# Second FFN: expert outputs scattered to token rows and loaded plainly, instead of stored by slot and gathered

**Trace summary.** One profiled execution on the slowest core, in us unless ns is written; L12 is line 12 of the kernel. 1 busy time (PEld: TensorE's weight loads), 2 busy tenths in 40 slices (PEclk: granted clock), 3 DMA queues, 4 the chain that ended last, 5 costly groups with the idle time before them and its releaser, 6 DMA issues.

```text
span 676.3 us, 11079 instructions
## 1 busy us (share of the span) xinstructions
PE 621.8 (92%) x3712; PEld 510.0 (75%) x3712; DVE 491.8 (73%) x1050; ACT 405.7 (60%) x830; POOL 295.0 (44%) x296
## 2 busy tenths in 40 slices
PE   7658669999999999999999999999999998899994
PEld 2346444545576788888888999999989988789983
DVE  5999999999976655546447766667759784685464
ACT  4785665556126644545457787777867768654441
POOL 1356520000334334345437556765645688540404
PEclk9688988999999999999999999999999999999998
DMA  7687854766644353444318623223200113254744
GB/s 198 200 278 236 276 189 131 200 209 200 166 123 150 105 186 119 156 154 158 125 47 271 229 90 133 92 79 115 74 32 32 56 63 86 79 173 158 218 140 126
DMA packets 58135, 98.90 MB, mean 146 GB/s; under 512 B 7000, under 2 KB 26976, under 8 KB 58080
## 3 DMA queue, kind: packets, MB, share of 16 engines
q1 hardware_dynamic: 56544, 94.00, 43.6%
q0 software_dynamic: 1536, 4.20, 1.9%
HBM read 78.51 MB, written 19.66 MB: 145 GB/s over the span
## 4 chain that ended last, share of the span: by engine, by line
PE 73%; DVE 14%; ACT 6%; issue 4%; POOL 1%; DMA 1%; POOLq 0%; DVEq 0%; SPq 0%; ACTq 0%
PE bank L99 17%; PE bank L100 16%; PE bank L101 16%; PE bank L640 6%; DVE state L1506 4%; PE bank L855 3%; PE bank L651 3%; PE bank L943 3%; PE bank L547 3%; PE bank L907 1%; DVE u_sb L1432 1%; DVE read_out L1516 1%; ACT bank L1054 1%; ACT probs L1303 1%; DVE head_out_lo L1423 1%
## 5 line engine op out<-in xcount | busy, mean ns | idle before, releaser
L2110 POOL TENSOR_TENSOR w_lo<-w_raw,w_hi 128x768 fp32r<-128x768 f32 (+1 forms) x70 | 112.4, 1607 | 172.5 <-ACT w_hi L1018 169.7
L99 PE MATMUL bank<-xt_hi,w_hi 128*128 128x512 f32 x224 | 91.0, 406 | 0.3 <-DVE hidden_lo L1423 0.3
L100 PE MATMUL bank<-xt_lo,w_hi 128*128 128x512 f32 x224 | 88.3, 394 | 0.0
L101 PE MATMUL bank<-xt_hi,w_lo 128*128 128x512 f32 x224 | 88.3, 394 | 0.0
L1018 ACT ACTIVATE w_hi<-w_raw 128x768 fp32r<-128x768 f32 (+1 forms) x70 | 52.1, 745 | 55.9 <-PE bank L101 45.0
L1303 ACT ACTIVATE probs<-scores,row_min 128x256 f32<-128x256 f32 x128 | 63.8, 501 | 17.5 <-DVE row_min L1924 17.5
L2217 POOL TENSOR_TENSOR probs<-probs,row_scale 128x512 f32<-128x512 f32 x64 | 66.6, 1041 | 5.0
L1924 DVE CUSTOM_DVE_ANT_0 scores<-bank,mask_bias 128x256 f32<-128x256 f32 x128 | 48.8, 420 | 17.3 <-PE bank L101 17.2
L547 PEld LDWEIGHTS bank<-identity,read_out 128*128 128x128 f32 x272 | 35.3, 156 | 30.0 <-DVE read_out L1516 15.0
L1018 ACT ACTIVATE probs_t_hi<-bank 128x512 fp32r<-128x512 f32 x64 | 38.2, 597 | 32.6 <-PE bank L855 32.3
L547 PE MATMUL bank<-identity,read_out 128*128 128x128 f32 x272 | 40.9, 302 | 13.3 <-DVE read_out L1516 10.8
(11 more groups left out here) (256 smaller groups left out, 1849.9 us busy)
## 6 DMA issues: line engine op xcount, KB each, us to landing
w_raw<-in_ffn_w SPq DMA_DIRECT2D x38, 384.0 KB, 3.3
b_rows<-bc_scratch SPq DMA_DIRECT2D x32, 256.0 KB, 4.8
c_rows<-bc_scratch SPq DMA_DIRECT2D x32, 256.0 KB, 4.2
w_raw<-fold_scratch SPq DMA_DIRECT2D x32, 256.0 KB, 2.7
experts<-in_ffn_w SPq DMA_DIRECT2D x16, 384.0 KB, 4.2
route_bc<-route_scratch SPq DMA_DIRECT2D x31, 192.0 KB, 3.4
slots_scratch<-nothing SPq DMA_DIRECT2D x2, 2944.0 KB, 13.1
slots_in<-slots_scratch SPq DMA_DIRECT2D x22, 256.0 KB, 2.8
```

The lines of the kernel that those rows point to most:

```text
L99: e.matmul(out, w_hi, m_hi, start=first, stop=False)
L100: e.matmul(out, w_hi, m_lo, start=False, stop=False)
L101: return e.matmul(out, w_lo, m_hi, start=False, stop=last)
L2110: e.tensor_tensor(lo[:, 0:n], w_raw[(p - WHOLE) % RAW][:, 0:n], hi[:, 0:n].bitcast(F32), ALU.subtract).then_inc(sem("w_lo"), 1)
```

**Starting point.**

| | before |
|---|---|
| time, median of 3 runs | 677.65 us (674.0 to 679.3) |
| the profiled execution's own time | 678.04 us |
| its span in the profile | 676.3 us |
| busy: PE, DVE, ACT, POOL | 621.8, 491.8, 405.7, 295.0 us |
| from 600 to 620 us: PE, DVE, ACT, POOL busy | 20.00, 11.61, 9.01, 6.75 us |
| from 658 to 677 us: PE, DVE, ACT, POOL busy | 8.48, 7.41, 2.54, 7.68 us |
| `slots_out` copies (rounds 0 to 23) | from 582.8 to 657.8 us |
| software DMA queue | 1536 packets, 4.20 MB |

**Computes.**

```python
def _L1_ffn_ref(x, centroids, gate_bias, wg_s, wu_s, wd_s, wg, wu, wd):   # x: 4 x 256 tokens, width 256
    shared = _swiglu(x, wg_s, wu_s, wd_s) * RATIO
    affinity = jax.nn.sigmoid(jnp.einsum('bsh,eh->bse', x, centroids))
    biased = affinity + gate_bias
    _, top_idx = jax.lax.top_k(biased, K)                                  # K = 2 of E = 16
    top_aff = jnp.take_along_axis(affinity, top_idx, axis=-1)
    weights = top_aff / (top_aff.sum(-1, keepdims=True) + EPS)
    mask = (jax.nn.one_hot(top_idx, E, dtype=x.dtype) * weights[..., None]).sum(-2)
    routed = jnp.zeros_like(x)
    for e in range(E):
        routed = routed + mask[..., e:e + 1] * _swiglu(x, wg[e], wu[e], wd[e])
    return shared + routed
...
x = x + _L1_ffn_ref(_layernorm(x, axis=-1), ...)
```

**Modification.** A row of the slots is now 258 numbers: x in the middle and one number at each side, which says to which row of `back_dram` the slot's output goes. GpSimd writes these numbers once into both sides of `x_norm` (an iota); a scatter for the first choice takes the row with the right side, one for the second the row with the left side, so that the other side stays zero. VectorE takes the larger of the two sides and of the slot's own number, so that unused slots go to rows that nobody reads. The outputs of every block are then scattered by these row numbers, by one indirect transfer of 128 rows for each block, into `back_dram`, where rows 23 * 128 and up are the 2 x 512 token rows. `back` is one tile and is loaded by SyncE with a plain transfer of 512 KB for each choice. There are six `slots_out` buffers instead of three. Some semaphores are merged, and the last additions stand in another order.

```diff
+ROW = WIDTH + 2
+OUTS = 6
...
-        x_norm = place("x_norm", [P, HC, WIDTH])
+        x_norm = place("x_norm", [P, HC, ROW])
...
-        back = [place(f"back{i}", [P, WIDTH]) for i in range(TOP1 * HC)]
+        back = place("back", [P, TOP1 * HC, WIDTH])
...
-        outs_dram = [nc.dram_tensor(f"outs_scratch{h}", (BLOCKS * P, WIDTH), F32).ap() for h in range(HALVES)]
+        slots_dram = [nc.dram_tensor(f"slots_scratch{h}", (BLOCKS * P, ROW), F32).ap() for h in range(HALVES)]
+        back_dram = [nc.dram_tensor(f"back_scratch{h}", (BLOCKS * P + TOP1 * HT, WIDTH), F32).ap() for h in range(HALVES)]
...
+        def outs_left(r):
+            return f"outs_sent{r % OUTS}", 16 * sum(blocks_in(n) for n in range(r % OUTS, r, OUTS))
...
# ScalarE, keep_slots(r)
-                at.wait_ge(f"outs_stored{r % 3}", 16 * (r // 3))
-                copy(slots_out[r % 3][:, 0:n, :].rearrange("p j w -> p (j w)"),
+                at.wait_ge(*outs_left(r))
+                copy(slots_out[r % OUTS][:, 0:n, :].rearrange("p j w -> p (j w)"),
                               bank[out_bank(r)][:, 0:n * WIDTH], "slots_out")
...
# VectorE, called once in every round for the round after it
+            def find_rows(r):
+
+                if r < ROUNDS:
+                    first, n = 2 * (r % PAIRS), blocks_in(r)
+                    at.wait_ge(f"ld_slots{r % 3}", 16 * (r // 3 + 1))
+                    at.wait_ge("row_of_slot", r)
+                    own.step(e.tensor_tensor(row_found[:, 0:n], slots_in[r % 3][:, 0:n, 0],
+                                             slots_in[r % 3][:, 0:n, ROW - 1], ALU.max))
+                    own.settle()
+                    at.wait_ge("consts", 20)
+                    e.tensor_tensor(row_of_slot[:, r, 0:n], row_found[:, 0:n], slot_numbers[:, first:first + n],
+                                    ALU.max).then_inc(sem("row_of_slot"), 1)
...
             for r in range(1, ROUNDS + 2):
...
                 copy_hid(r - 1)
+                find_rows(r + 1)
...
-                if PAIRS + 7 <= r <= PAIRS + 10:
-                    add_routed(0, range(2 * (r - PAIRS - 7), 2 * (r - PAIRS - 6)))
+                if PAIRS + 8 <= r <= PAIRS + 11:
+                    add_routed(0, range(2 * (r - PAIRS - 8), 2 * (r - PAIRS - 7)))
...
             add_routed(1, range(HC))
-            add_acc(9, 0)
-            add_acc(9, 1)
-            add_routed(1, range(HC, TOP1 * HC))
+            for pair in range(HC // 2):
+                add_routed(1, range(HC + 2 * pair, HC + 2 * pair + 2))
+                add_acc(9, pair)
...
# GpSimd
+                side = slice(0, ROW - 1) if m else slice(1, ROW)
+                e.indirect_dma_start(slots_dram[h].rearrange("n w -> (n w)").unsqueeze(1),
+                                     bass.IndirectOffsetOnAxis(slot_of_token[h][:, m, j:j + 1], 0),
+                                     x_norm[:, j, side], None).then_inc(sem(f"scattered{h}"), 16)
+
+            def scatter_outs(r):
+
+                at.wait_ge("slots_out", r + 1)
+                at.wait_ge("row_of_slot", r + 1)
+                for j in range(blocks_in(r)):
+                    e.indirect_dma_start(back_dram[r // PAIRS], bass.IndirectOffsetOnAxis(row_of_slot[:, r, j:j + 1], 0),
+                                         slots_out[r % OUTS][:, j, :], None).then_inc(sem(f"outs_sent{r % OUTS}"), 16)
...
+            for r in range(5):
+                scatter_outs(r)
             for i in range(TOP1 * HC):
                 scatter_x(1, i)
-            gather_outs(0)
-            gather_outs(1)
+            for r in range(5, ROUNDS):
+                scatter_outs(r)
...
# SyncE
                 at.wait_ge(f"scattered{r // PAIRS}", 16 * TOP1 * HC)
                 at.wait_ge("slots_turn", r - 2)
+                at.wait_ge("row_of_slot", r - 2)
...
+            def load_back(h, m):
+
+                at.wait_ge("routed", h * TOP1 * HC)
+                last = (h + 1) * PAIRS - m
+                for r in range(last - OUTS, last):
+                    at.wait_ge(*outs_left(r + OUTS))
+                first = BLOCKS * P + m * HT
+                load(back[:, m * HC:(m + 1) * HC, :],
+                     back_dram[h][first:first + HT, :].rearrange("(j p) w -> p j w", p=P), f"back{m}")
...
                 load_slots(r + 3)
-                store_slots(r - 2)
+                if r == PAIRS + 5:
+                    load_back(0, 1)
+                    load_back(0, 0)
+            load_back(1, 1)
+            load_back(1, 0)
```

More of the change, by code:

```diff
@@ L244, in build @@
         top[0] = region_of["xt_whole"]
-        nothing = place("nothing", [P, WIDTH])
+        nothing = place("nothing", [P, ROW])
         every = place("every", [P, P])
@@ L262, in build @@
         sel_sums = place("sel_sums", [P, HC, E1])
+        slot_numbers = place("slot_numbers", [P, BLOCKS])
         assert top[0] <= region_of["small_sb"]
         top[0] = attention_end
-        slots_in = [place(f"slots_in{i}", [P, 2, WIDTH]) for i in range(3)]
+        slots_in = [place(f"slots_in{i}", [P, 2, ROW]) for i in range(3)]
+        row_of_slot = place("row_of_slot", [P, ROUNDS, 2], I32)
+        row_found = place("row_found", [P, 2])
         assert top[0] <= region_of["experts"]
@@ L277, in build @@
         slots_lo = [place(f"slots_lo{i}", [P, WH, 2 * P], F32R) for i in range(2)]
-        back = [place(f"back{i}", [P, WIDTH]) for i in range(TOP1 * HC)]
+        back = place("back", [P, TOP1 * HC, WIDTH])
+        after = top[0]
+        top[0] = region_of["hid_t1"] + 4 * 2 * P
+        slots_out.append(place("slots_out3", [P, 2, WIDTH]))
+        assert top[0] <= region_of["mask_bias"]
+        top[0] = region_of["acc_sb"]
+        slots_out += [place(f"slots_out{i}", [P, 2, WIDTH]) for i in range(4, OUTS)]
+        assert top[0] <= region_of["logits"]
+        top[0] = after
         shared_hidden = [split_pair(f"shared_hidden{i}", [P, HT]) for i in range(3)]
@@ L294, in build @@
         route_dram = [nc.dram_tensor(f"route_scratch{h}", (E0, HT), F32).ap() for h in range(HALVES)]
-        slots_dram = [nc.dram_tensor(f"slots_scratch{h}", (BLOCKS * P, WIDTH), F32).ap() for h in range(HALVES)]
-        outs_dram = [nc.dram_tensor(f"outs_scratch{h}", (BLOCKS * P, WIDTH), F32).ap() for h in range(HALVES)]
+        slots_dram = [nc.dram_tensor(f"slots_scratch{h}", (BLOCKS * P, ROW), F32).ap() for h in range(HALVES)]
+        back_dram = [nc.dram_tensor(f"back_scratch{h}", (BLOCKS * P + TOP1 * HT, WIDTH), F32).ap() for h in range(HALVES)]
         x_dram = x.rearrange("b (c p) w -> p (b c) w", p=P)
@@ L589, in turn_x @@
                 for j in range(HC):
-                    last = e.transpose(ps[:, j * P:(j + 1) * P], x_norm[:, j, w * P:(w + 1) * P], identity[:, :])
+                    last = e.transpose(ps[:, j * P:(j + 1) * P], x_norm[:, j, 1 + w * P:1 + (w + 1) * P], identity[:, :])
                 last.then_inc(sem("x_turn"), 1)
@@ L604, in route_logits @@
                 at.wait_ge("xt_lo", xt_turned(k))
-                at.wait_ge("gates_split", 4)
+                at.wait_ge("inputs_split", 4)
                 ps = misc(("logits", r), ("route_t", r + 1), ring)
@@ L838, in scores @@
                 g, j = i // (GROUP * HB), i // HB
-                at.wait_ge("ctx_split", 1)
+                at.wait_ge("inputs_split", 5)
                 at.wait_ge("q_lo", j + 1)
@@ L907, in turn_slots @@
                         last = e.transpose(ps[:, (w * 2 + j) * P:(w * 2 + j + 1) * P],
-                                           slots_in[r % 3][:, j, w * P:(w + 1) * P], identity[:, :])
+                                           slots_in[r % 3][:, j, 1 + w * P:1 + (w + 1) * P], identity[:, :])
                 last.then_inc(sem("slots_turn"), 1)
@@ L1043, in scan_decay @@
                 i = h * DS + n
-                at.wait_ge("decay_ready", 2)
+                at.wait_ge("decay_ready", 3)
                 at.wait_ge("delta", 2 * h + 2)
@@ L1142, in normalise_x @@
                 for j in chunks:
-                    last = e.activation(x_norm[:, j, :], x_tok[:, h * HC + j, :], ACT.Identity,
+                    last = e.activation(x_norm[:, j, 1:1 + WIDTH], x_tok[:, h * HC + j, :], ACT.Identity,
                                         bias=x_shift[:, j:j + 1], scale=rstd[h][:, j:j + 1])
@@ L1205, in _ @@
             e.preload_act_table_set("natural_log_exp_and_others")
-            e.activation(decay[:, :, :], a_log, ACT.Exp).then_inc(sem("a_exp"), 1)
+            e.activation(decay[:, :, :], a_log, ACT.Exp).then_inc(sem("decay_ready"), 1)
             activate_delta(0)
@@ L1457, in normalise_x @@
                 for j in range(HC):
-                    last = e.tensor_scalar(x_norm[:, j, :], x_tok[:, h * HC + j, :], mean_var[h][:, j, 0:1],
+                    last = e.tensor_scalar(x_norm[:, j, 1:1 + WIDTH], x_tok[:, h * HC + j, :], mean_var[h][:, j, 0:1],
                                            rstd[h][:, j:j + 1], ALU.subtract, ALU.mult)
```

(43 more changed lines are left out.)

**Forecast.** TensorE paces the rounds; the tail chain sets the end: last scatter issued 661.3, landed 663.7, second load 668.0, last store 671.3 instead of 673.7. Gain about 2.3 us, up to 1 us given back: 676.0 us, range 671.5 to 681.0.

**Effect.** About level: a run takes 0.41% more time than it did.

The changed kernel takes 681.27 us (median, 677.32 to 684.03), the kernel before on the same chips 678.34 us. The ratio is 1.0041, with a 95% interval of 1.0027 to 1.0055: about 2.8 us slower, where a gain was forecast. The profiled execution took 682.73 us, its span is 681.0 us against 676.3.

What follows compares the result with a forecast made beforehand.

Steps and rivals of the forecast that it cites:

- a shorter tail behind the last round: After the last round: eight gathers go, scatters and two plain loads come; last store starts near 671.3 instead of 673.7.
- two tiny VectorE operations per round fit mostly into its idle time: VectorE in the expert rounds: the small row-finding operations cost little; where VectorE is loaded they give back some time.
- the bound of 1 us: Tiny VectorE operations and slightly longer unaligned rows together give back up to 1 us of the gain.
- GpSimd's lag: Last four rounds: round 20 ready at 653.7, seven blocks at 1.26 us each, last scatter issued at about 661.3.
- The scatter: In the tail: the last scatter, issued at about 661.3, lands 2.4 us later, near 663.7.
- the plain load of 512 KB: In the tail: the second plain load shares queues with the first and takes 4 to 4.5 us, to 668.0.
- the additions behind it: In the tail: VectorE does four adds and both shared-expert additions behind the second load, 3.1 us instead of 1.7.
- The forecast's own sum: End of the tail: second load landed at 668.0, then 3.1 us of VectorE additions, last store starting near 671.3.
- The route to slower that was named: GpSimd takes 1.6 us per scatter instead of 1.26, falls behind after the second half's scatter; about 683 us; slower chance 0.08.
- the six buffers would cover the second half's scatter: In the long stretch of rounds: ten microseconds of GpSimd scattering the second half's x are caught up by six buffers.
- The rival, wider rows and more DMA work,: All rounds: rows of 258 numbers and additional DMA work slow them; follow-up theory without a stated chance.

**Why the prediction was wrong.**

The forecast was 676.0 us, a gain of about 2 us from a shorter tail behind the last round. Measured were 681.27 us, 0.41% over the kernel before. In what follows, stages are counted from the start of ScalarE's table load near 571 us, just ahead of the point where the rounds begin to give outputs.

**The main cause.** The four small VectorE operations that find the rows of rounds 0 and 1 were priced as nearly free. They stand just ahead of the second half's additions and norm, have both inputs in SBUF, and run while GpSimd subtracts the split expert weights. There they took 0.67, 0.16, 1.26 and 1.19 us instead of 0.15 each, because each slow one lasted until a GpSimd operation ended. The additions started 2.7 us later (9.19 us after the table load, before 6.47). In program order round 1's product and the copy of round 0's hidden values stood behind them, and TensorE waited for that copy; round 0's output came 15.85 us after the table load, before 12.21. Four such operations added alone to the kernel before, with nothing else of the change, made it 0.37% slower (680.52 us, interval 0.21 to 0.53%), nearly as much as the whole change; two of these four were held up, and the additions started 1.6 us later. With one SBUF input each, in the changed kernel, the same work took 0.15 to 0.21 us for each operation beside the same GpSimd operations, and the additions started 2.3 us earlier. The Trainium skill's page "SBUF — State Buffer", section "Who interferes with whom", says that a VectorE instruction with two SBUF inputs contends with a GpSimd instruction that reads SBUF, and that one with at most one SBUF input, outside the two-port performance modes, does not; the trace agrees on both, with 1.26 us against 0.15 us.

**The step of the prediction that failed** is "two tiny VectorE operations per round fit mostly into its idle time", with the bound of 1 us on what they (and longer rows) give back. In the changed kernel the first four of them alone held up VectorE by 2.7 us. The step counted VectorE's idle time over the rounds and neither looked at what stood behind the first two calls nor at what GpSimd did at that moment.

**A wait that it left out.** The load of round 3 had to wait until the rows of round 0 had been read from the buffer that it overwrites. It started at 577.90 instead of 574.71, and TensorE waited 2.1 us for it. From 1.5 us after that wait, at about 582.1 us, to about 588.9 us the granted clock was 0.50, that is 1.2 GHz. Of the 3.6 us by which the first output came later, 2.7 are VectorE's; the other 0.9 lie behind the start of the additions, where the matmuls ran at the low clock (the four down products took 1.91 us instead of 1.12). Another 0.95 us was lost between the first and the second output, also at the low clock. The wait by itself cost little: with the one-input operations TensorE waited 1.77 us, the clock stayed at 1.00, and the first output came only 0.3 us later than in the kernel before. With this load held 0.65 us longer still, the clock fell, and in that execution the first output came another 2.0 us later. So the clock doesn't fall every time, and where it fell, wait and low clock cost some 2 us; by the ratios of all executions the two kernels can't be told apart (1.0021 and 1.0031). With both the one-input operations and `find_rows(0)` and `find_rows(1)` moved ahead of VectorE's subtraction for round 1 (`slots_lo`), the wait and the fall were gone and the kernel was level with the one before (678.05 us, ratio 0.9994, interval 0.9977 to 1.0012).

**The tail was right in kind and a little small in size.** The gain forecast was 2.3 us, and it was 1.4 us (17.1 us from the last output to the end, before 18.5). GpSimd's lag was forecast well: the last scatter was issued 4.0 us after the last output started, where the forecast had 3.5. The scatter took 2.48 us to land (forecast 2.4), the plain load of 512 KB another 4.62 us (forecast 4 to 4.5), and the additions behind it 3.4 us (forecast 3.1). The forecast's own sum is 0.2 us off: 668.0 and 3.1 us make 671.1, where it has 671.3.

**The rounds between lost about 1 us more** than the low clock explains: from the second output to the last it took 72.2 us instead of 71.2. Half of it, 0.5 us, lies between the outputs of rounds 8 and 9, and there a second wait that the forecast left out shows. GpSimd scatters the outputs of rounds 0 to 4 ahead of the second half's x, so the last scatter of x was issued at 616.22 instead of 607.64, the load of the second half's first round (12) started at 618.87 instead of 610.62, and TensorE waited for it:

```profile
621.83 0.66 PE L923 MATMUL bank<-identity,slots_in 128*128 128x128 f32 x4 [0.29 <-DMA slots_in<-slots_scratch]
```

Another 0.2 us lies between the outputs of rounds 6 and 7, where TensorE waited 0.16 us for a split of VectorE. With both the one-input operations and the early place it took 1.9 us longer from first to last output than before: 0.3 between the first two, 0.8 between those of rounds 5 and 7, where TensorE waited 0.5 us for a split of VectorE, 0.2 between rounds 8 and 9, 0.4 between rounds 17 and 18. In the profiled execution its tail was 0.6 us shorter than before (17.9 us against 18.5), less than that. What made these rounds longer was not tested.

**The account** of the two profiled executions: 2.7 us VectorE's delay, 0.9 and 0.95 at the low clock, 1.0 in the later rounds, less 1.4 in the tail, is 4.1 us; 0.6 us lay ahead of the stage. The medians differ by 2.9 us. The times of the changed kernel lie in two groups, 677.3 to 678.7 and 679.4 to 684.0, and both profiled executions were of the upper one. What tells the groups apart stays open: the 4 us between them are more than the 2 us that the low clock of this stage cost. The granted clock averaged over the whole execution goes with them, though: 0.969 to 0.982 (median 0.982) in the lower group, 0.955 to 0.977 (median 0.966) in the upper one. The 6.8 us of low clock in this stage can lower that mean by only 0.005 (6.8 us at half the clock in 681 us), so much of the difference must lie elsewhere. In all profiled executions the low clock outside this stage lay in the first 125 us, which hold nothing of the second FFN, and in the tail.

**The route to slower that was named**, GpSimd falling behind because a scatter takes 1.6 us, did not happen: the scatters left one per 1.26 us, and by 634 us GpSimd had caught up, so the forecast was right that the six buffers would cover the second half's scatter. It did not ask when that scatter itself would be done.

**The rival, wider rows and more DMA work,** doesn't explain the loss at the start of the rounds: the slots of 258 numbers landed in 2.8 us like those of 256, and that loss went with edits that left all this in place. For the 1 to 1.9 us in the later rounds it was not tested.

**What to carry to other kernels.**

A small operation is priced by where it stands: ask which work stands behind it on its engine, and what the engine beside it is running then; an average of idle time tells neither. When an input buffer gets a second reader, the load that reuses the buffer waits for that reader too, so the reader belongs as early as the buffer's first one. For small VectorE work beside a busy GpSimd, a form with one SBUF input (a reduction over a strided view, a number for each partition) wasn't held up here: one more instruction of 0.2 us for each round bought back 2.3 us at this place. And when an engine gets new work in its queue, ask what stands behind that work there too: the scatters of five rounds held up the second half's x.

**What the runs showed of the hardware.**

- A VectorE operation of 128x2 with both inputs in SBUF took 0.15 us alone and up to 1.26 us beside GpSimd's 128x512 subtractions, and 1.75 us beside its 128x768 one. Each slow one ended when a GpSimd operation ended. Not all were held up: one that started at 578.96, 0.01 us ahead of GpSimd's subtraction at 578.97, took 0.16 us, and two beside GpSimd's operation of 128x4 (1.04 us, at 583.87) took 0.15 and 0.16 us.
- With one input in SBUF, a reduction (0.15 us) and an operation with a number for each partition (0.2 us) kept their times beside the same 128x512 subtractions.
- Beside GpSimd's indirect DMA instructions (0.96 us each, one per 1.26 us) the two-input operations took 0.15 to 0.22 us: they were not held up by those.
- Where TensorE had waited 2.0, 2.1 and 2.4 us for a load, the granted clock fell from 1.00 to 0.50 within about 1.5 us of going on, and stayed there for 3 to 7 us; behind a single wait of 3.14 us, in the kernel before with four small operations added, and behind one of 1.77 us it stayed at 1.00.
